# New issue orders for the five engines of a fused token, state-space and mixture-of-experts kernel

### What does this kernel compute?

```python
# token stage: q, k, v are projections of x, ew = exp(w_bias * local_mask)
num = einsum('ts,nsd->ntd', ew, exp(k) * v)
den = einsum('ts,nsd->ntd', ew, exp(k))
h = layernorm((sigmoid(q) * num / den) @ out_w + out_b + flatten(x))
h = concatenate([h, txt], axis=1)                     # 256 + 128 rows of 256
# state-space stage ("mamba"), 512 channels, 16 states, along 384 time steps
x_in, z = split(layernorm(h) @ W_in)
xc = silu(conv4(x_in));  dt, Bm, Cm = split(xc @ W_x);  d = softplus(dt @ W_dt + b_dt)
state = state * exp(d * A) + (d * xc) * Bm[t];  y[t] = sum_s state * Cm[t]
h = h + layernorm(x + ((y + xc * D) * silu(z)) @ W_out)
# experts: the block below twice, the second time on the first one's result
zn = rmsnorm(z);  combine = top_k_weights(zn)         # 8 experts
z = z + sum_e combine[e] * (silu(zn @ w1[e].T) @ w2[e].T)
```

### What does the change do?

The lists are written anew. No stage is added or dropped, and the code of the stages, their buffers and waits are as before; what differs is each engine's order of stages, and where a period is cut. The `START` lists change in the same manner, and for item 0 alone `tok_norm+` goes from behind `db.11.0` to behind `db.13.0`. The `PERIOD` lists:

```diff
 PERIOD = {
     "SP": """
-        c_load.3- c_load.4- c_load.5- c_load.6- c_load.7- c_load.8- c_load.9- txt_load x_load+ c_load.10-
-        c_load.11- c_load.12- c_load.13- c_load.14- c_load.15- c_rows c_load.0 c_load.1 store-- c_load.2
+        c_load.2- c_load.3- c_load.4- c_load.5- c_load.6- c_load.7- c_load.8- c_load.9- txt_load x_load+
+        c_load.10- c_load.11- c_load.12- c_load.13- c_load.14- c_load.15- c_rows c_load.0 c_load.1 store--
     """,
     "PE": """
-        widen_z.2- down.2.2-- widen_z.3- up.4.1-- cast.2- up.5.0-- down.3.0-- cast.3- down.3.1-- down.3.2--
-        down.4.0-- cast.4- up.5.1-- down.4.1-- up.6.0-- project.0 down.4.2-- cast.5- project.1 down.5.0--
-        down.5.1-- up.6.1-- down.5.2-- up.7.0-- project.2 cast.6- down.6.0-- up.7.1-- down.6.1-- project.3
-        cast.7- down.6.2-- down.7.0-- mix.0 cast.8- down.7.1-- down.7.2-- mix.1 turn_mixed turn_z.1.0--
-        turn_z.1.1-- turn_z.1.2-- cast.9- mix_out up.8.0-- logits.1-- up.8.1-- cast.10- up.9.0-- down.8.0--
-        up.9.1-- down.8.1-- down.8.2-- up.10.0-- down.9.0-- up.10.1-- turn_x2.0 up.11.0-- cast.11- turn_x2.1
-        down.9.1-- down.9.2-- cast.12- down.10.0-- up.11.1-- cast.13- up.12.0-- down.10.1-- down.10.2-- cast.14-
-        down.11.0-- down.11.1-- up.12.1-- down.11.2-- up.13.0-- cast.15- up.13.1-- down.12.0-- up.14.0--
-        widen_x.0 widen_x.1 down.12.1-- widen_x.2 down.12.2-- down.13.0-- up.14.1-- mamba_out.0- mamba_out.1-
-        mamba_out.2- up.15.0-- widen_x.3 down.13.1-- down.13.2-- dbc turn_z.0.0- turn_z.0.1- turn_z.0.2-
-        up.15.1-- delta.0 down.14.0-- up.0.0- delta.1 delta.2 down.14.1-- down.14.2-- delta.3 down.15.0--
-        up.0.1- down.15.1-- up.1.0- down.15.2-- down.0.0- down.0.1- up.1.1- logits.0- up.2.0- down.0.2-
-        widen_z.0 cast.0 down.1.0- up.2.1- down.1.1- up.3.0- widen_z.1 down.1.2- cast.1 down.2.0- up.3.1-
-        down.2.1- up.4.0-
+        down.1.2-- cast.1- widen_z.2- down.2.0-- up.3.1-- down.2.1-- widen_z.3- up.4.0-- cast.2- down.2.2--
+        down.3.0-- down.3.1-- up.4.1-- cast.3- down.3.2-- project.0 up.5.0-- down.4.0-- cast.4- down.4.1--
+        up.5.1-- down.4.2-- up.6.0-- cast.5- project.1 down.5.0-- down.5.1-- up.6.1-- cast.6- down.5.2--
+        up.7.0-- project.2 down.6.0-- cast.7- up.7.1-- down.6.1-- down.6.2-- project.3 cast.8- down.7.0-- mix.0
+        down.7.1-- down.7.2-- mix.1 cast.9- turn_mixed turn_z.1.0-- turn_z.1.1-- turn_z.1.2-- mix_out up.8.0--
+        logits.1-- up.8.1-- up.9.0-- cast.10- up.9.1-- down.8.0-- up.10.0-- down.8.1-- down.8.2-- down.9.0--
+        up.10.1-- up.11.0-- down.9.1-- down.9.2-- cast.11- down.10.0-- up.11.1-- down.10.1-- turn_x2.0 up.12.0--
+        turn_x2.1 down.10.2-- cast.12- down.11.0-- up.12.1-- down.11.1-- cast.13- down.11.2-- up.13.0--
+        down.12.0-- cast.14- down.12.1-- up.13.1-- down.12.2-- up.14.0-- cast.15- up.14.1-- down.13.0--
+        up.15.0-- widen_x.0 widen_x.1 down.13.1-- down.13.2-- down.14.0-- mamba_out.0- mamba_out.1- mamba_out.2-
+        widen_x.2 widen_x.3 up.15.1-- down.14.1-- down.14.2-- turn_z.0.0- turn_z.0.1- turn_z.0.2- down.15.0--
+        dbc up.0.0- delta.0 up.0.1- delta.1 delta.2 down.15.1-- delta.3 down.15.2-- up.1.0- logits.0- down.0.0-
+        up.1.1- down.0.1- up.2.0- down.0.2- widen_z.0 cast.0 down.1.0- up.2.1- down.1.1- widen_z.1 up.3.0-
     """,
     "ACT": """
-        decay.4- sz.2- silu.4.0-- silu.4.1-- sz.3- silu.4.2-- silu.4.3-- decay.5- silu.5.0-- silu.5.1--
-        silu.5.2-- silu.5.3-- decay.6- tok_exp.0 decay.7- silu.6.0-- silu.6.1-- tok_exp.1 silu.6.2-- silu.6.3--
-        decay.8- silu.7.0-- silu.7.1-- tok_exp.2 silu.7.2-- silu.7.3-- tok_exp.3 decay.9- square.0-- decay.10-
-        square.1-- square.2-- ytt high.1-- decay.11- silu.8.0-- silu.8.1-- silu.8.2-- silu.8.3-- silu.9.0--
-        silu.9.1-- lg_exp.1-- decay.12- silu.9.2-- silu.9.3-- silu.10.0-- silu.10.1-- silu.10.2-- silu.10.3--
-        x2t.0 decay.13- x2t.1 silu.11.0-- silu.11.1-- silu.11.2-- silu.11.3-- decay.14- decay.15- silu.12.0--
-        silu.12.1-- silu.12.2-- silu.12.3-- silu.13.0-- silu.13.1-- silu.13.2-- silu.13.3-- tap.0 tap.1 tap.2
-        silu.14.0-- silu.14.1-- u.0 silu.14.2-- silu.14.3-- u.1 u.2 tap.3 u.3 silu.15.0-- silu.15.1-- dt high.0-
-        silu.15.2-- silu.15.3-- abs.0 abs.1 abs.2 silu.0.0- silu.0.1- abs.3 ex silu.0.2- silu.0.3- ln silu.1.0-
-        silu.1.1- y_init silu.1.2- silu.1.3- decay.0 lg_exp.0- decay.1 silu.2.0- silu.2.1- silu.2.2- silu.2.3-
-        sz.0 decay.2 decay.3 silu.3.0- silu.3.1- silu.3.2- silu.3.3- sz.1
+        decay.1- silu.3.0-- silu.3.1-- sz.2- decay.2- silu.3.2-- silu.3.3-- sz.3- decay.3- silu.4.0-- silu.4.1--
+        decay.4- silu.4.2-- silu.4.3-- decay.5- silu.5.0-- silu.5.1-- tok_exp.0 silu.5.2-- silu.5.3-- decay.6-
+        silu.6.0-- silu.6.1-- tok_exp.1 silu.6.2-- silu.6.3-- decay.7- silu.7.0-- silu.7.1-- silu.7.2--
+        silu.7.3-- tok_exp.2 decay.8- tok_exp.3 decay.9- square.0-- decay.10- square.1-- square.2-- ytt high.1--
+        decay.11- silu.8.0-- silu.8.1-- silu.8.2-- silu.8.3-- silu.9.0-- silu.9.1-- silu.9.2-- silu.9.3--
+        lg_exp.1-- decay.12- silu.10.0-- silu.10.1-- silu.10.2-- silu.10.3-- silu.11.0-- silu.11.1-- decay.13-
+        silu.11.2-- silu.11.3-- x2t.0 x2t.1 silu.12.0-- silu.12.1-- decay.14- silu.12.2-- silu.12.3-- decay.15-
+        silu.13.0-- silu.13.1-- silu.13.2-- silu.13.3-- silu.14.0-- silu.14.1-- silu.14.2-- silu.14.3-- tap.0
+        tap.1 silu.15.0-- silu.15.1-- u.0 u.1 tap.2 tap.3 silu.15.2-- silu.15.3-- u.2 high.0- u.3 dt silu.0.0-
+        silu.0.1- abs.0 silu.0.2- silu.0.3- abs.1 abs.2 abs.3 ex silu.1.0- silu.1.1- ln silu.1.2- silu.1.3-
+        lg_exp.0- y_init silu.2.0- silu.2.1- sz.0 decay.0 silu.2.2- silu.2.3- sz.1
     """,
     "DVE": """
-        add.2.1-- db.2.0- scan.2.0- db.2.1- scan.2.1- add.2.2-- add.3.0-- db.3.0- scan.3.0- db.3.1- add.3.1--
-        add.3.2-- scan.3.1- db.4.0- scan.4.0- db.4.1- scan.4.1- add.4.0-- add.4.1-- tok_kv.0 db.5.0- scan.5.0-
-        add.4.2-- add.5.0-- db.5.1- tok_kv.1 scan.5.1- add.5.1-- add.5.2-- db.6.0- scan.6.0- db.6.1- scan.6.1-
-        tok_kv.2 add.6.0-- add.6.1-- db.7.0- scan.7.0- tok_kv.3 db.7.1- add.6.2-- add.7.0-- scan.7.1- tok_y.0
-        db.8.0- add.7.1-- add.7.2-- scan.8.0- ms-- tok_y.1 zn.1.0-- zn.1.1-- zn.1.2-- db.8.1- scan.8.1- db.9.0-
-        low.1-- scan.9.0- tok_stats db.9.1- shift.1-- scan.9.1- tok_norm db.10.0- scan.10.0- weigh.1-- add.8.0--
-        add.8.1-- tok_x2 db.10.1- add.8.2-- add.9.0-- scan.10.1- db.11.0- scan.11.0- db.11.1- scan.11.1-
-        add.9.1-- add.9.2-- db.12.0- scan.12.0- db.12.1- scan.12.1- db.13.0- scan.13.0- db.13.1- scan.13.1-
-        add.10.0-- add.10.1-- db.14.0- scan.14.0- add.10.2-- add.11.0-- db.14.1- scan.14.1- add.11.1--
-        add.11.2-- db.15.0- scan.15.0- db.15.1- scan.15.1- finish.0- conv.0 add.12.0-- add.12.1-- finish.1-
-        conv.1 add.12.2-- add.13.0-- conv.2 out_stats.0- out_stats.1- out_stats.2- out_norm- conv.3 z- zn.0.0-
-        zn.0.1- zn.0.2- add.13.1-- add.13.2-- bc low.0- xb.0 xb.1 xb.2 add.14.0-- add.14.1-- xb.3 add.14.2--
-        add.15.0-- ope del add.15.1-- add.15.2-- shift.0- weigh.0- add.0.0- add.0.1- add.0.2- add.1.0- db.0.0
-        scan.0.0 db.0.1 scan.0.1 add.1.1- add.1.2- db.1.0 scan.1.0 db.1.1 scan.1.1 add.2.0-
+        scan.0.1- add.1.1-- add.1.2-- db.1.0- scan.1.0- db.1.1- scan.1.1- add.2.0-- add.2.1-- db.2.0- scan.2.0-
+        db.2.1- add.2.2-- add.3.0-- scan.2.1- db.3.0- scan.3.0- add.3.1-- add.3.2-- db.3.1- scan.3.1- db.4.0-
+        scan.4.0- add.4.0-- add.4.1-- db.4.1- scan.4.1- tok_kv.0 db.5.0- scan.5.0- add.4.2-- add.5.0-- db.5.1-
+        scan.5.1- tok_kv.1 db.6.0- scan.6.0- add.5.1-- add.5.2-- db.6.1- scan.6.1- db.7.0- scan.7.0- db.7.1-
+        add.6.0-- add.6.1-- tok_kv.2 scan.7.1- tok_kv.3 db.8.0- add.6.2-- add.7.0-- scan.8.0- tok_y.0 add.7.1--
+        add.7.2-- db.8.1- ms-- tok_y.1 zn.1.0-- zn.1.1-- zn.1.2-- scan.8.1- db.9.0- low.1-- scan.9.0- tok_stats
+        shift.1-- db.9.1- scan.9.1- db.10.0- tok_norm weigh.1-- add.8.0-- add.8.1-- add.8.2-- add.9.0--
+        scan.10.0- db.10.1- scan.10.1- add.9.1-- add.9.2-- tok_x2 db.11.0- add.10.0-- add.10.1-- scan.11.0-
+        db.11.1- scan.11.1- db.12.0- scan.12.0- add.10.2-- add.11.0-- db.12.1- scan.12.1- db.13.0- add.11.1--
+        add.11.2-- scan.13.0- db.13.1- scan.13.1- add.12.0-- add.12.1-- db.14.0- scan.14.0- db.14.1- scan.14.1-
+        db.15.0- scan.15.0- db.15.1- add.12.2-- add.13.0-- scan.15.1- finish.0- finish.1- conv.0 add.13.1--
+        conv.1 out_stats.0- add.13.2-- out_stats.1- out_stats.2- out_norm- conv.2 zn.0.0- zn.0.1- zn.0.2- z-
+        add.14.0-- conv.3 add.14.1-- low.0- add.14.2-- add.15.0-- bc xb.0 xb.1 xb.2 xb.3 add.15.1-- add.15.2--
+        ope shift.0- del weigh.0- add.0.0- add.0.1- add.0.2- add.1.0- db.0.0 scan.0.0 db.0.1
     """,
     "POOL": """
-        sum.1- c_times.2- sum.2- c_times.3- sum.3- c_times.4- sum.4- c_times.5- sum.5- c_times.6- sum.6-
```

(69 more changed lines are left out.)

10 lines of the change are left out of this document (5 added, 5 removed).

### What did one profiled run look like?

The page is one execution under the profiler, slowest core; times in us unless marked ns, Lnnn a source line. Parts: engine busy times, 40 slices in busy tenths (PEclk is TensorE's granted clock), DMA queues, the critical chain, the costliest instruction groups (busy, mean ns, idle before and its releaser), DMA issues. The chain is left out here.

```text
span 1884.7 us, 21962 instructions
## 1 busy us (share of the span) xinstructions
PE 1581.5 (84%) x7792; PEld 1122.7 (60%) x7792; DVE 1386.7 (74%) x2137; ACT 1006.1 (53%) x1613; POOL 907.5 (48%) x309
## 2 busy tenths in 40 slices
...
DMA packets 28424, 49.30 MB, mean 26 GB/s; under 512 B 3722, under 2 KB 24716, under 8 KB 28060
## 3 DMA queue, kind: packets, MB, share of 16 engines
...
## 5 line engine op out<-in xcount | busy, mean ns | idle before, releaser
L418 PE MATMUL YP<-W,HH 128*128 128x256 f32 x3072 | 709.9, 380 | 3.9 <-DVE Z L981 3.9
L1030 POOL TENSOR_TENSOR ST<-ST,CB 128x1536 f32<-128x1536 f32 x120 | 413.3, 3445 | 472.1 <-DVE ST L857 472.0
L418 PEld LDWEIGHTS YP<-W,HH 128*128 128x128 f32 x3072 | 576.0, 190 | 104.8 <-ACT HH L678 12.7
L418 PE MATMUL HP<-ZNT,W 128*128 128x384 f16 x3072 | 556.1, 333 | 24.8 <-ACT HH L678 18.9
L857 DVE TENSOR_TENSOR_SCAN ST<-DA,MP 128x768 f32<-128x768 f32 x256 | 448.6, 1752 | 23.8 <-ACT DA L660 4.1
L678 ACT ACTIVATE HH<-HP,UNSCALE 128x384 f32<-128x384 f32 x512 | 283.4, 579 | 326.0 <-PE HP L418 221.8
L418 PEld LDWEIGHTS HP<-ZNT,W 128*128 128x128 f16 x3072 | 301.5, 100 | 241.9 <-ACT HH L678 32.7
L1040 POOL TENSOR_TENSOR U<-U,ST 128x1536 f32<-128x1536 f32 x120 | 412.7, 3439 | 9.4
L660 ACT ACTIVATE DA<-DEL,CHAN 128x383 f32<-128x383 f32 x512 | 271.8, 602 | 95.6 <-DVE ST L857 94.9
L847 DVE TENSOR_TENSOR MP<-DU,MP 128x768 f32<-128x768 f32 x256 | 245.7, 960 | 93.8 <-PE MP L418 80.4
L981 DVE SCALAR_TENSOR_TENSOR Z<-YP,COMB,Z 128x256 f32<-128x256 f32 x384 | 166.0, 476 | 142.4 <-PE YP L418 140.0
...
## 6 DMA issues: line engine op xcount, KB each, us to landing
CB<-rows_c SPq DMA_DIRECT2D x128, 192.0 KB, 3.0
...
```

What stands on the lines that cost most here:

```text
L418: return nc.tensor.matmul(out_, lhsT, rhs, start=(k == 0), stop=(k == n - 1))
L1030: g.tensor_tensor(ST[:, s % RING], ST[:, s % RING], CB[:, n % CBS, :].unsqueeze(1).to_broadcast([P, M, T]), ALU.mult).then_inc(hc_made, 1)
```

### How long did it take before?

| | before |
|---|---|
| median of 3 runs | 1886.95 us (1885.29 to 1888.73) |
| profiled execution, its own time | 1886.55 us |
| its span in the trace | 1884.7 us |
| TensorE matmuls busy | 1581.5 us, 84% |
| VectorE busy | 1386.7 us, 74% |
| ScalarE busy | 1006.1 us, 53% |
| GpSimd busy | 907.5 us, 48% |
| granted TensorE clock, mean | 0.926 of full speed |
| one scan on VectorE, 128x768, mean | 1752 ns |
| one `db` product on VectorE, mean | 960 ns |

### What did the forecast say?

TensorE was taken to bound the middle of the kernel. A net 3.7 us in each of six periods, about 22 us, less 3 us for reappearing waits, gave 1886.95 - 19 = 1868 us, range 1847 to 1893.

### Faster or slower?

New time over old: 0.9659, so faster.

| | before | after |
|---|---|---|
| median | 1887.84 us (1885.29 to 1888.73, 4 runs) | 1823.21 us (1821.99 to 1824.12, 4 runs) |
| span of the profiled execution | 1884.7 us | 1819.9 us |
| TensorE matmuls busy | 1581.5 us | 1570.3 us |
| TensorE idle (span less busy) | 303.2 us | 249.6 us |
| granted TensorE clock, mean | 0.926 | 0.941 |

The ratio is 0.9659, with a 95% interval of 0.9643 to 0.9676. The kernel became 64.6 us faster by the medians, 64.8 us by the two spans: 53.6 us of that is idle time of TensorE, 11.2 us is shorter busy time with the same 7792 matmul instructions. That split is of one execution each: over its four executions the mean clock of the kernel after is 0.930 to 0.941, over those of the kernel before 0.918 to 0.933.

The account below looks back on a forecast made before the run.

Parts of the forecast that it names:

- 3.7 us of waiting: Net waiting removed per period, in six periods with token work and experts together: 4.7 + 1 - 2 us, about 22 us.
- 3 us back in all: Taken off the total gain of about 22 us, for waits that reappear elsewhere in the kernel.
- TensorE bounds the middle, and its waits for VectorE are the reserve: Middle of the kernel: over 210 us TensorE is busy for 189.4 us, VectorE for 170.0 us.
- two long waits: About half of TensorE's idle time: turn_mixed waits 5.1 us for tok_y, turn_x2.0 waits 4.7 us for tok_x2.
- The 4.7 us before turn_x2 vanish, since 10.8 us of other work goes in front: At turn_x2.0: ready ups, downs and a cast move ahead, so its 4.7 us wait for tok_x2 counts as removed.
- About 1 us at turn_mixed: Ahead of tok_y.1 a 0.96 us product replaces a 1.75 us scan, and cast.9 fills part of the hole: about 1 us.
- The waits around conv and dbc grow by 2 us: Next item's conv and dbc: fewer downs left over beside them, so the 1.7 us wait for conv may grow by 2 us.
- Head and busy work stay: The kernel's head and its busy work were taken as unchanged, so only waits alter the 1886.95 us.
- The feared hole of 5.1 us at turn_z.0 and up.0.0: End of the state-space stage, seven items: uncovered work opens 5.1 us each, giving 1904 us; slower by over 0.2% had 0.22.

### Why was the prediction right in its direction and wrong in its size?

**The main cause.** TensorE works its list in order, and in every period it stood for 20.4 us, in 15 waits, at stages whose input was late; the new lists leave 11.4 us. With only the stretch from the first logits to the end of `down.7.2` in its new order the kernel took 1854.7 us (32.6 us less). With the stretch behind `up.10.1` new as well it took 1824.7 us (another 30 us by the medians, 32 by the ratios), as fast as the whole change at 1823.2 us. The short stretch between the two rounds of experts, new alone, made it 11.2 us slower, and added to the other two it changed nothing measurable. TensorE's idle time fell by 53.6 us, which is 9.0 us in each of six periods and most of the 64.8 us of the spans.

The prediction was 1868 us (1847 to 1893); 1823.2 us lies below its range. Its sum took 3.7 us of waiting away in each of six periods and gave 3 us back in all; the traces show 9.0 us a period. Point by point:

- *TensorE bounds the middle, and its waits for VectorE are the reserve*: right, and it is why the direction was right. It also said that two long waits were the place to look, as half of the idle time. That was the step that failed: it put the many short waits at nothing. Beside the conv's 1.7 us the same view listed casts waiting for `db` 4.4 us, `up` for `silu` 2.3 us, and 2.2 us more in four small ones. Of the 9.0 us, the two long waits gave 3.8 us, where the sum had 5.7. The casts gave 4.4 us, and the waits for `tok_kv`, `add` and the first `tok_y` 1.7 us; 0.5 us came back around the conv and 0.4 us at `up`. The stretch of the first round of experts, from which the sum had only a part of its 1 us at `turn_mixed`, gives 32.6 us alone; its first half, new alone (casts 1 to 4, ScalarE's decays between the silus), gives about 15 us while neither long wait moves (5.1 and 4.6 us after it).
- *The 4.7 us before turn_x2 vanish, since 10.8 us of other work goes in front*: wrong, 3.3 us stayed. The prediction saw that `tok_x2` slipped by two scans but gave the slip no price. In its new place it runs beside GpSimd's multiplication and sum, and three operations that took 1.1 us take 6.8 us. With `tok_x2` alone put back behind add.8.1 it takes 1.05 us, the wait is gone, and the kernel takes 1810.2 us, 13 us less than the change as made.
- *About 1 us at turn_mixed*: the right mechanism, too small. The wait fell by 2.4 us, from 5.1 to 2.7 us. With casts 1 to 4 alone moved it was still 5.1 us; with the part added that takes scan.8.0 away from in front of `tok_y.1` it was 2.8 us.
- *The waits around conv and dbc grow by 2 us*, too much: they grew by 0.5 us. The waits for the conv and for u were 1.7 and 0.5 us; now they are none and 1.0 us, and `mamba_out` has new waits of 1.1 and 0.6 us.
- *Head and busy work stay*: the head did, by the trace (TensorE reached the logits of the first item after 263 and 264 us). The busy time fell by 11.2 us as the mean clock rose from 0.926 to 0.941; other executions of the changed kernel had 0.930 and were 2 us longer at most, so this share is loosely known. It can have either sign: with only the short stretch between the two rounds new, idle time fell by 20.7 us and busy time rose by 32.5 us at a clock of 0.918.
- *The feared hole of 5.1 us at turn_z.0 and up.0.0* did not open: in neither kernel does the trace have a wait of over 0.14 us there in the middle periods.
